# Attention kernel of a two-layer model: setup loads merged into the first attention stage, first group's stacks laid within SBUF

## What was changed

The setup stage is gone. Its loads, casts and splits stand in stage_attn0, each load with a semaphore of its own, and the engines wait for each where they need it. The raw weights and tables lie in the tiles that the feed-forward weights fill later; these are now loaded at batch 1 of the loop, their scales taken at batch 3 instead of 0, and quantising starts at batch 4 instead of 1. The pieces of group 0 run in the order K, X, Q, V. Its key and query parts aren't stored to DRAM: lay_stack copies them from SBUF to SBUF in 12 transfers a stack, each from 128 partitions into 8. VectorE makes the lowest parts of group 0, in place of GpSimd. The select rows of the key stacks come as bits from the host instead of ScalarE's casts. In later groups the store of the keys is issued ahead of the next load of context, and the loads of context wait for the split of the group before instead of its last value product. The product of the relative-bias line moves into batch 0.

```diff
@@ -91,86 +91,19 @@
 
 
 
+def lay_stack(eng, tile, parts, order, loaded):
+
+    row = 0
+    for first, n in order:
+        for a in range(first, first + n):
+            for m in range(C):
+                at = row * DK + m * DK // C
+                eng.dma_start(tile[at:at + DK // C, :, :], parts[:, a, m, :]).then_inc(loaded, 16)
+            row += 1
+
+
 Q_ORDER = ((0, 1), (0, 1), (0, 2), (1, 2))
 K_ORDER = ((0, 3), (0, 2), (0, 1))
-
-
-def stage_setup0(nc, ap, dram, keep, x_first, c_first):
-
-    with ExitStack() as ctx:
...
-            @block.scalar
-            def _(act):
...
-                act.wait_ge(loaded, 16 * len(loads))
-                for w in raw:
-                    nc.scalar.activation(keep[w][0][:, :, :], raw[w][:, :, :], ACT.Copy,
-                                         scale=DK ** -0.5 if w == "wq" else 1.0).then_inc(high_ready, 1)
...
@@ -229,6 +162,9 @@
     K0, K1, V0, V1, X0, X1, Q0, Q1 = range(8)
     PIECES = 8
     AHEAD = 16
+    FIRST_ORDER = (K0, K1, X0, X1, Q0, Q1, V0, V1)
+    kind = lambda j: (j // PIECES, FIRST_ORDER[j] if j < PIECES else j % PIECES)
+    place_of = lambda g, i: PIECES * g + (i if g else FIRST_ORDER.index(i))
     w_names = w4["names"]
     w_blocks = {n: [(r, c) for c in range(C) for r in range(FC)] if n != "w_down" else
...
+        ks_first, qs_first = sem("ks_first"), sem("qs_first")
+        LAID = 16 * STACK // DK * C
...
+        thirds = lambda t, n: t[:, n * C * D:(n + 1) * C * D].rearrange("p (c n) -> p c n", c=C)
+        spare = w4["q"]["w_up"]
+        raw = {w: thirds(w4["q"]["w_down"], n) for n, w in enumerate(("wk", "wq", "wv"))}
+        raw["wo"] = thirds(spare, 0)
+        edge = C * D
...
-        W_SCALES, W_START, W_STEPS = (0, 6, 10), 1, 4 * 4 * len(w_names)
+        W_SCALES, W_START, W_STEPS = (3, 6, 10), 4, 4 * 4 * len(w_names)
 
         def w_done(t):
 
-            return sum(3 if n % G > 1 else 1 for n in range(W_START, t))
+            return sum(3 if n % G else 2 for n in range(W_START, t))
...
+        def wait_lowest(eng, g, n):
+
+            if g == 0:
+                eng.wait_ge(lo_first, n + 1)
+            elif g > 0:
+                eng.wait_ge(lo_ready, 2 * (g - 1) + n + 1)
+
...
-                        wait_from_one(sp, piece_mm, PIECES * (g - 2) + V1 + 1)
+                        wait_from_one(sp, c_low, g - 1)
...
                     if j >= W_FIRST + 4:
                         return
+                    if g == 0:
+                        return
                     if i == X1 and g < NG:
+                        wait_lowest(sp, g, 0)
+                        store_parts("k0", kp, g, k_stored)
                         load_c(g + 2)
                     if i == X1 and NG - 2 <= g < NG:
                         load_own(g - NG + 2)
-                    if i == X1 and g < NG:
-                        sp.wait_ge(lo_ready, 2 * g + 1)
-                        store_parts("k0", kp, g, k_stored)
                     if i == Q1 and g < NG:
                         load_parts("k0", ks, K_ORDER, g, k_stored, ks_loaded)
-                    if i == K1 + 1 and g > 0:
-                        sp.wait_ge(lo_ready, 2 * g)
+                    if i == K1 + 1 and g > 1:
+                        wait_lowest(sp, g - 1, 1)
                         store_parts("q0", qp, g - 1, q_stored)
-                    if i == K1 + 2 and g > 0:
+                    if i == K1 + 2 and g > 1:
                         load_parts("q0", qs, Q_ORDER, g - 1, q_stored, qs_loaded)
...
+                sp.dma_start(x[0][:, :, :], ap["x"][0:G, :, :].rearrange("b q d -> q b d")).then_inc(x_here, 16)
+                sp.dma_start(keep["ident"][:, :], ap["ident"]).then_inc(ident_here, 16)
+                load_weight(sp, "wq")
+                sp.dma_start(keep["bq"][:, :], ap["bq"]).then_inc(b_here["bq"], 16)
+                sp.dma_start(keep["mask"][:, :], ap["mask"]).then_inc(mask_here, 16)
                 load_c(1)
                 load_x(1)
-                sp.dma_start(dram["line"], keep["line"][:, :]).then_inc(line_stored, 16)
+                wait_lowest(sp, 0, 0)
+                lay_stack(sp, ks[0], kp[0], K_ORDER, ks_first)
                 sp.wait_ge(mask_neg, 1)
                 sp.dma_start(dram["mask_row"][:, :], pads[:, :]).then_inc(mask_stored, 16)
-                for g in range(2, XSLOTS):
-                    load_x(g)
+                for u in range(2):
+                    sp.dma_start(ks[u][STACK:ROWS, :, :].bitcast(U16), ap["select_bits"]).then_inc(select_here, 16)
+                wait_lowest(sp, 0, 1)
+                lay_stack(sp, qs[0], qp[0], Q_ORDER, qs_first)
+                load_x(2)
+                load_c(2)
                 sp.wait_ge(pads_built, 2 * SLOTS)
                 sp.wait_ge(mask_stored, 16)
                 for t in range(SLOTS - 1):
                     load_pads(t)
+                load_weight(sp, "wo")
+                sp.dma_start(keep["bo"][:, :], ap["bo"].rearrange("(a n) -> a n", a=1).to_broadcast([T, D]))\
...
+                load_x(3)
                 for j in range(AHEAD):
                     piece(j)
-                for n in w_names:
-                    sp.dma_start(w4["q"][n][:, :], ap[n]).then_inc(w_loaded, 16)
-                for tile, n in ((wk1, "wk1"), (wv1, "wv1")):
-                    sp.dma_start(tile[:, :, :], ap[n].rearrange("(c p) n -> p c n", p=128)).then_inc(w1_loaded, 16)
                 for t in range(B + 2):
                     if t + SLOTS - 1 < B:
                         load_pads(t + SLOTS - 1)
+                    if t == 1:
+                        sp.wait_ge(line_ready, 1)
+                        sp.dma_start(dram["line"], keep["line"][:, :]).then_inc(line_stored, 16)
+                        sp.wait_ge(w_split, 4)
+                        sp.wait_ge(built, BUILT)
+                        for n in w_names:
+                            sp.dma_start(w4["q"][n][:, :], ap[n]).then_inc(w_loaded, 16)
+                        for tile, n in ((wk1, "wk1"), (wv1, "wv1")):
+                            sp.dma_start(tile[:, :, :], ap[n].rearrange("(c p) n -> p c n", p=128)).then_inc(w1_loaded, 16)
                     between(t, 0, piece)
...
@@ -512,8 +517,12 @@
                                              keep["ident"][:, :])
                     elif i in (K0, K1):
                         pe.wait_ge(c_low, g + 1)
+                        if g == 0:
+                            pe.wait_ge(w_split, 1)
                         last = project(out[:, 0:GT], "wk", i - K0, c_parts)
...
-                        pe.wait_ge(ks_loaded[u], 16 * len(K_ORDER) * (t // G // 2 + 1))
-                        pe.wait_ge(qs_loaded[u], 16 * len(Q_ORDER) * (t // G // 2 + 1))
+                        if t == 0:
+                            pe.wait_ge(ks_first, LAID)
+                            pe.wait_ge(qs_first, LAID)
+                        else:
+                            pe.wait_ge(ks_loaded[u], 16 * len(K_ORDER) * ((t // G + 1) // 2))
+                            pe.wait_ge(qs_loaded[u], 16 * len(Q_ORDER) * ((t // G + 1) // 2))
                     if h == 0:
                         pe.wait_ge(pad_loaded[t % SLOTS], 2 * 16 * (t // SLOTS + 1))
+                    if t == 0 and h == 0:
...
@@ -653,13 +674,18 @@
                     between(t, 3, piece)
                     if tail:
                         out_product(t - 1)
+                    if t == 0:
+                        pe.wait_ge(line_here, 2 * 16)
+                        nc.tensor.matmul(M_[0:H, 0:LINE], rel, onehot, start=True, stop=True).then_inc(line_mm, 1)
 
...
+                    if j == place_of(0, V0):
+                        middle(0, qp, qrest, 1)
...
+                def weight_high(w):
+                    act.wait_ge(w_here[w], 16)
+                    nc.scalar.activation(keep[w][0], raw[w], ACT.Copy, scale=DK ** -0.5 if w == "wq" else 1.0)\
+                        .then_inc(w_round, 1)
+
+                for h in range(C):
+                    act.dma_start(c_first[:, h, :, :], ap["ctxT"][h * 128:(h + 1) * 128, 0:G, 0:T]).then_inc(c_here, 16)
+                load_weight(act, "wk")
+                act.dma_start(keep["bk"][:, :], ap["bk"]).then_inc(b_here["bk"], 16)
...
+                act.wait_ge(c_here, 16 * C)
                 nc.scalar.copy(c_parts[0], c_first[:, :, :, :].rearrange("p c b n -> p c (b n)")).then_inc(c_high, 1)
-                select(0, slice(0, H))
+                weight_high("wk")
+                weight_high("wq")
+                act.wait_ge(b_here["bk"], 16)
                 normalise(0)
                 for j in range(AHEAD):
                     piece(j)
+                    if j == place_of(0, X1):
+                        middle(0, kp, krest, 0)
+                        weight_high("wv")
                 place_minus(0, 0)
+                weight_high("wo")
+                act.wait_ge(gates_here, 2 * 16)
```

(130 more changed lines are left out.)

45 lines of the change are left out of this document (24 added, 21 removed).

## The program it belongs to

```python
# B, T, D = 32, 100, 256; context 32 x 361 x 256; 16 heads of 16
x = x + tanh(g_xattn[0]) * attn0(layernorm(x), ctx, ctx, Wq, bq, Wk, bk, Wv, bv, Wo, bo, mask, causal=1)
x = x + tanh(g_ffn[0]) * ffn0(layernorm(x), w_gate, w_up, w_down)   # 4-bit blocks of weights, 16-bit activations
x = x + tanh(g_xattn[1]) * attn1(layernorm(x), ctx, wq, wk, wv, wo, rel_bias)
x = x + tanh(g_ffn[1]) * (layernorm(x) @ sign(weight).T)

def attn0(q, k, v, ...):
    qh = (q @ Wq.T + bq).reshape(B, T, H, DK).transpose(0, 2, 1, 3)      # kh, vh likewise
    logits = einsum('bhqd,bhkd->bhqk', qh, kh) / sqrt(DK)                # causal and key mask to -inf
    return einsum('bhqk,bhkd->bhqd', softmax(logits), vh).transpose(...).reshape(B, T, D) @ Wo.T + bo
```

## Baseline

| what | value |
|---|---|
| time, median of 3 runs | 712.36 us (711.31 to 712.94) |
| profiled execution | 715.38 us; span of its slowest core 712.5 us |
| spans of the cores | 699.4 to 712.5 us, granted clock 0.856 to 0.862 |
| busy in the span | PE 70%, DVE 68%, ACT 61%, POOL 33% |
| 0 to 23 us | PE busy 1.71 us, DMA share 0.42, 102 GB/s |
| 23 to 33 us | PE busy 7.68 us, DMA share 0.62 |
| 33 to 45 us | PE busy 7.32 us, clock 0.69 |
| 45 to 55 us | PE busy 7.67 us, DMA share 0.89 |
| 55 to 65 us | PE busy 0.71 us, DMA share 0.84 |
| 65 to 80 us | PE busy 11.83 us, clock 0.67 |
| 80 to 100 us | PE busy 12.58 us, clock 0.83 |
| 100 to 130 us | PE busy 28.79 us, clock 1.00 |

### Profiler output for the unedited kernel

The page is one execution under the profiler, slowest core; times in us unless marked ns, Lnnn a source line. Parts: engine busy times, 40 slices in busy tenths (PEclk is TensorE's granted clock), DMA queues, the critical chain, the costliest instruction groups (busy, mean ns, idle before and its releaser), DMA issues. The chain is left out here.

```text
span 712.5 us, 13466 instructions; the slowest of 8 cores (699.4 to 712.5 us)
## 1 busy us (share of the span) xinstructions
PE 499.8 (70%) x4835; PEld 427.2 (60%) x4835; DVE 481.9 (68%) x1088; ACT 433.9 (61%) x751; POOL 231.7 (33%) x253
## 2 busy tenths in 40 slices
PE   0463789898999999889838999976300056439884
PEld 0462678787878888767628999866200056126662
DVE  0543378888878887656455764999999943437872
ACT  1731678777778788856614655986948534237551
POOL 0240256575665667122210003524017602300000
PEclk9976889999999999999977999996755566557997
DMA  5377966766676857514424000000000075896100
GB/s 130 96 151 153 252 122 156 159 142 139 140 147 147 165 118 168 122 34 97 98 55 162 0 1 1 0 1 0 0 0 0 0 165 117 146 173 131 48 8 12
DMA packets 61429, 66.88 MB, mean 94 GB/s; under 512 B 28832, under 2 KB 58677, under 8 KB 59445
## 3 DMA queue, kind: packets, MB, share of 16 engines
q1 hardware_dynamic: 57789, 62.32, 40.6%
q10 hardware_dynamic: 3576, 3.71, 2.1%
HBM read 48.06 MB, written 17.96 MB: 93 GB/s over the span
## 5 line engine op out<-in xcount | busy, mean ns | idle before, releaser
L875 DVE TENSOR_REDUCE b_S<-b_S 100x8 f32<-100x800 f32 x64 | 63.6, 994 | 31.8 <-PE b_S L537 31.8
L713 ACT CAST b_qs<-b_ST 16x400 bf16<-16x400 f32 x128 | 56.0, 483 | 42.4 <-PE b_ST L562 41.4
L722 ACT ACTIVATE b_p<-b_ST 100x400 f32<-100x400 f32 x128 | 57.4, 500 | 8.8 <-PE b_ST L537 7.8
L996 POOL TENSOR_TENSOR b_rstd<-b_ve,neg_half 100x1 f32<-100x1 f32 x32 | 17.8, 557 | 119.7 <-DVE b_ve L906 119.7
L534 PE MATMUL b_S<-b_pad_rhs,ones_ident 101*100 101x400 bf16 x128 | 44.5, 348 | 11.8 <-issue 11.8
L537 PEld LDWEIGHTS b_S<-b_ks,b_qs 96*100 96x100 bf16 x512 | 44.0, 131 | 6.5
L1739 DVE CUSTOM_DVE_ANT_0 h_biased<-h_S,h_bias 100x361 f32<-100x361 f32 x64 | 32.4, 528 | 21.2 <-PE h_S L1462 14.8
L537 PEld LDWEIGHTS b_ST<-b_qs,b_ks 112*100 112x100 bf16 x512 | 42.5, 127 | 6.1
L537 PE MATMUL b_S<-b_ks,b_qs 96*100 96x100 bf16 x512 | 46.1, 214 | 0.0
L76 PE MATMUL c_P<-ident,part 128*128 128x128 f32 x5 | 1.9, 423 | 62.7 <-DVE part L1293 37.3
L71 PE MATMUL c_P<-c_xhigh,c_w_up_high 128*128 128x400 f32 x96 | 36.3, 378 | 13.2 <-ACT up L1131 13.2
(11 more groups left out here) (336 smaller groups left out, 1791.1 us busy)
## 6 DMA issues: line engine op xcount, KB each, us to landing
b_qs<-scratch_q SPq DMA_DIRECT2D x16, 400.0 KB, 7.9
scratch_k<-b_kp SPq DMA_DIRECT2D x8, 600.0 KB, 5.3
b_ks<-scratch_k SPq DMA_DIRECT2D x8, 600.0 KB, 7.0
scratch_q<-b_qp SPq DMA_DIRECT2D x8, 600.0 KB, 4.3
b_ks<-scratch_k SPq DMA_DIRECT2D x8, 400.0 KB, 8.4
b_qs<-scratch_q SPq DMA_DIRECT2D x16, 200.0 KB, 5.2
scratch_xn1T<-xnT SPq DMA_DIRECT2D x28, 100.0 KB
up<-scratch_xn1T SPq DMA_DIRECT2D x7, 400.0 KB, 8.5
```

Of the source, the lines that this page charges most:

```text
L713: nc.scalar.copy(qs[t // G % 2][STACK:ROWS, HALF * h + 4 * b:HALF * h + 4 * b + 4, t % G * T:(t % G + 1) * T], ST[(4 * t + 2 * h) % len(ST ...
L722: nc.scalar.activation(p[r][:, :, :].rearrange("p j n -> p (j n)"), ST[n % len(ST)][0:T, 0:4 * T], ACT.Exp).then_inc(p_ready, 1)
L875: dve.tensor_reduce(top.rearrange("p (a j) -> p a j", a=2), SC[:, :, 0:4 * T].rearrange("p a (j n) -> p a j n", n=T), AX_X, ALU.max)\
L996: pool.tensor_tensor(rstd[:, :], ve[:, :], keep["neg_half"][0:T, 0:1], ALU.pow).then_inc(pow1, 1)
```

## Expected

The first 87 us, where TensorE mostly waits, were taken to bound the gain: -19 us at the first maximum (-12.5, -9, +2.5), -6 us from scales, 1 to 2 us given back, sum -24 us: 688 us, between 677 and 699.

## Timing with the edit

Slower: a run takes 2.7% more time than it did.

| what | before | after |
|---|---|---|
| time, median of 4 runs | 712.65 us (711.31 to 714.09) | 733.27 us (729.97 to 733.83) |
| ratio | | 1.0273, 95% interval 1.0238 to 1.0309 |
| spans of the 8 cores, profiled execution | 699.4 to 712.5 us | 720.3 to 729.9 us |
| granted clock | 0.856 to 0.862 | 0.847 to 0.854 |

The prediction was 688 us, between 677 and 699, and faster. The kernel is 20.6 us slower. The kernel before was measured again beside the experiments: 714.21 us beside the first four, 713.63 us beside the last two. The ratio of an experiment is to that time.

What follows compares the result with a forecast made beforehand.

Steps and rivals of the forecast that it cites:

- Where the change acts, and that later groups follow in order: First 87 us, TensorE mostly waiting; later groups follow in order, so a cut there moves the end nearly in full.
- The first product moves from 25.3 to 12.5 us: Setup: context, x, key and query weights load first, no barrier; first product of keys from 25.32 to 12.5 us, -12.5 us.
- Twelve issues of 0.45 us and 7 to 8 us of transfer: Group 0's query lay: parts go out at about 27 us, issues and transfer end near 40 us, before the pieces end.
- The first maximum, put at 47 us: Batch 0's scores: first maximum moves from 66.50 to about 47 us, -19 us.
- strongest way to the other side: Group 0's lay: 24 transfers into 8 partitions on few DMA engines, over 20 us a stack; 717 us; slower given 0.04.
- The query stack needs no store, so 9 us of the wait go: Ahead of the first maximum: without group 0's query store and reload the pieces end last, 9 us of wait go.
- Values last in group 0, and a context split that nothing hides: Groups 0 and 1: values come last, group 1's context split is no longer hidden behind the queries, +2.5 us.
- Scales at batch 3 instead of 0 give 6 us: Feed-forward weights' scales on VectorE, for which TensorE waits 6.4 us, are taken at batch 3 instead of 0: -6 us.
- The sum is faster than before, by 24 us: Whole kernel: all gains and give-backs sum to -24 us, 688 us; faster given 0.94.

Runs made afterwards that it cites:

- the first four: On the changed kernel: group 0's stacks over DRAM, 720.98 us; lay to 16 partitions, 719.65; weights' loads behind group 1's query stack, 726.29; DRAM and weights edits together, 711.04.
- the last two: Group 2's x loaded ahead of the lays, on the changed kernel, 732.46 us; three ScalarE issues given to SyncE, on top of the DRAM and weights edits, 701.88 us.

## Looking back

### Why the prediction was wrong

**The main cause of the 20.6 us is the lay of group 0's stacks within SBUF.** Each of its 24 transfers goes from 128 partitions into 8, and the DMA engines are then 55% busy and move 69 GB/s (46 to 54 us). The query stack's twelve issues held SyncE for 19.59 us, and the mask rows that the first scores need were issued at 65 to 71 us. With the stacks put back over DRAM at the same places, the first maximum of the scores came at 63.3 instead of 75.0 us and the kernel took 720.98 instead of 733.27 us. With the same 24 transfers of the same rows sent to 16 partitions instead of 8 (the rows then lie in wrong places, so this shows the time only), the DMA share went to 1.15, the rate to 120 GB/s, the twelve issues to 9.06 us and the kernel to 719.65 us. How much of this is the late landing of the query stack and how much the late issue of the mask rows, the context and x behind it isn't split: no run moved those ahead of the lay.

The Trainium skill, page "DMA: Bandwidth & Descriptors", section "Why a DMA increments its semaphore by 16 and not by 1", says that a transfer runs on the largest number of engines, at most 16, that divides the slowest dimension of both sides. By that rule 128 partitions into 8 run on 8 engines and 128 into 16 on all 16; the trace agrees with DMA shares of 0.55 and 1.15, and of 0.58 and 1.15 from 34 to 36 us, where nothing but the lay is under way.

**The second cause is the new place of the feed-forward weights' loads.** At batch 1 they stand right ahead of the store of group 1's query parts, which batch 4 needs. Store to load took 10.7 us (8.5 us before), and batch 4's first maximum came 8.4 us later after the one ahead of it than in the kernel before (12.0 against 3.6 us, medians of the cores). With these loads behind the load of that stack (and the relative-bias line's store behind it too, scales at batches 4, 7 and 10, quantising from batch 5) the way from batch 0 to batch 5 took 41.3 instead of 52.5 us and the kernel 726.29 us. That edit has a price of its own, 4.1 us between batches 8 and 11, the cause of which is open. With both causes undone the kernel took 711.04 us, a ratio of 0.9944 (0.9925 to 0.9963) to the kernel before, which took 714.21 us beside it. Neither edit alone made the change a gain: 1.0089 with the stacks over DRAM, 1.0158 with the weights later.

Point by point:

- *Where the change acts, and that later groups follow in order.* Right. The difference at batch 5 was 14.4 us, at the last maximum of the stage 17.1 us, in the median span 20.5 us.
- *The first product moves from 25.3 to 12.5 us, since its needs come first: -12.5 us.* Wrong by 8 us; it came at 20.94 us, a gain of 4.4 us. The estimate of the transfers was close, since with three issues taken off ScalarE the first product started at 13.89 us. What failed is that ScalarE was taken to be free to compute once its data were there. It issues its half of the loads first, and the last two issues took 4.93 and 7.57 us. The profile before had the sign: single issues of 4.02 us on SyncE and 2.87 us on ScalarE, behind three and five others.
- *Twelve issues of 0.45 us and 7 to 8 us of transfer, so the query stack is there near 40 us.* This is the step that failed, and the largest miss of the sum. An issue took 0.61 us (median) for the keys and 1.54 us for the queries, behind transfers that weren't done, and the last query issue only started at 57.1 us. The 7 to 8 us fit loads of this stack out of DRAM (7.9 us to land, median, before), and those go into 16 partitions and more. The first maximum, put at 47 us, came at 75.0 us: 28 us of the 45 us between forecast and outcome, some 8 of them from the late start. The prediction's own strongest way to the other side, few DMA engines for a target of 8 partitions, 20 us a stack and a first maximum near 70 us, was what happened. It had been put at 717 us, a price with neither the late start nor the weights' new place in it, and slower had been given a chance of 0.04.
- *The query stack needs no store, so 9 us of the wait go.* Not shown even where the lay is fast: sent to 16 partitions the first maximum came at 62.2 us, 3.8 us ahead of the kernel before, and over DRAM at 63.3 us. About this much had been won at the first product.
- *Values last in group 0, and a context split that nothing hides, cost 2.5 us.* Near: TensorE waited 3.4 us for the split of group 1's context.
- *Scales at batch 3 instead of 0 give 6 us.* The gain came: batch 1's second to batch 2's first maximum took 4.4 instead of 9.0 us. What was missing is the price of the loads at their new place, 8.4 us at batch 4 and 3.3 us at batch 5, against the 6.3 us won from batch 1 to 3. The sum counted what the old place of these loads cost and took the new one as free.
- *The sum is faster than before, by 24 us.* Wrong as the change stands. That the merged start and the later scales are worth their time shows only with the rest out of the way: with the stacks over DRAM, the weights later and three issues moved off ScalarE, the kernel took 701.88 us, a ratio of 0.9825 (0.9780 to 0.9870). That is half of the 24 us, and its first maximum came at 54.6 us, still 7 us behind the forecast.

The trace alone would have misled. VectorE waited 20.5 us for group 2's x, issued behind the lay, and this held the last piece ahead of the first scores. With that load issued ahead of the lay the piece was done 20 us earlier and the kernel took 732.46 us, the same: the mask rows, issued behind the lay as well, came as late as x. Several waits that end within 2 us of each other are one wait.

Open: the 3.4 us between the last maximum and the end of the span in the medians, none of which is on cores 3 and 7; and what in ScalarE's issues of 4.93 and 7.57 us takes so long. On the latter, the same section of the Trainium skill gives a single engine as the outcome for 127 partitions, a number that nothing from 2 to 16 divides. The two tables have 101 partitions, the same kind of number, and the issue of 4.93 us is one of them; that of 7.57 us, the value bias behind it, has 100. No run here tells their part from that of the loads ahead of them.

### What to carry to other kernels

Before a bounce over DRAM is replaced by transfers within SBUF, look at the number of target partitions of each: here 16 gave a DMA share of 1.15 and 8 gave 0.55, and the lay into 8 cost 12 us against the way over DRAM. And compare with the bounce itself: even into 16 partitions the lay was no faster than it (719.65 and 720.98 us). An engine that issues transfers and then computes is busy until its last issue is through, so long or late-needed loads belong on an engine with nothing to do. When a load is moved off one critical place, look at what stands right behind its new place: 2.8 MB of weights, moved away from batch 0, cost more ahead of batch 4's stack (11.7 us by batch 5) than they had cost before (6.3 us).

### What the runs showed of the hardware that was not expected

- Transfers of 100 KB from 128 partitions into 8, in rows of 800 B: DMA share 0.55, 69 GB/s. Into 16 partitions: 1.15, 120 GB/s.
- An issue of the same transfer takes 0.61 us (median of the twelve that start with the DMA engines idle) and up to 3.72 us in the twelve behind them. ScalarE's first instruction of its own work, a table load, came at 17.0 us, right behind its last issue, and at 4.2 us with the last three issues moved to SyncE.
- The way over DRAM, a store of 0.6 MB and loads of 1.2 MB into the stack, holds SyncE for less time than twelve direct transfers into 8 partitions: 14.0 us from the store to the last load's issue for the queries, against 19.59 us. From store to first load it took 12.3 us behind other loads and 3.4 us for the keys, where the DMA engines were idle.
